# Second mixture of experts on tokens sorted by expert, with the row scatters behind the roots of each step

**Trace summary.** How to read it: one execution, slowest core, us unless ns; L and a number is a source line. 1 busy time by engine, 2 the same in 40 slices (tenths; PEclk the granted TensorE clock), 3 DMA queues, 4 the chain that set the end, 5 groups by cost and what they waited for, 6 DMA issues and landing times.

```text
span 1700.1 us, 30323 instructions
## 1 busy us (share of the span) xinstructions
PE 1358.8 (80%) x9380; PEld 1110.5 (65%) x9380; DVE 1087.6 (64%) x3984; ACT 844.9 (50%) x1857; POOL 511.8 (30%) x476
## 2 busy tenths in 40 slices
PE   3998699998379994566845889888888988888898
PEld 2454345554279994344634888877788887778887
DVE  2466467766535443576435777777787777778766
ACT  1988588888056662111123445445444544544443
POOL 0001533223435553000025232333233233323320
PEclk8999799999689997688855999999899999989999
DMA  2885211000257772123500000000000000000000
GB/s 85 232 242 170 106 39 39 30 19 17 59 175 242 236 222 80 63 94 115 182 19 15 10 19 18 13 18 5 18 18 18 18 13 18 5 18 18 4 5 9
DMA packets 75018, 115.91 MB, mean 68 GB/s; under 512 B 9524, under 2 KB 61414, under 8 KB 74540
## 3 DMA queue, kind: packets, MB, share of 16 engines
q1 hardware_dynamic: 67492, 102.50, 19.5%
q0 software_dynamic: 7168, 11.75, 2.0%
q10 hardware_dynamic: 264, 0.50, 0.1%
HBM read 68.32 MB, written 46.36 MB: 67 GB/s over the span
## 4 chain that ended last, share of the span: by engine, by line
issue 31%; POOL 9%; PE 5%; DVE 3%; ACT 2%; POOLq 0%; DVEq 0%; ACTq 0%
POOL crs L1223 2%; PE bank L1366 2%; POOL acc L1260 1%; PE bank L1374 1%; POOL x L1246 1%; POOL h_all L1248 1%; POOL x L1230 1%; POOL x L1228 1%; POOL h_all L1238 1%; DVE cst L187 1%; DVE h_all L1672 1%; PE bank L1329 0%; DVE cmv L191 0%; DVE xn L1541 0%; PE bank L1338 0%
## 5 line engine op out<-in xcount | busy, mean ns | idle before, releaser
L703 ACT ACTIVATE arena<-hk,hq 128x325 f32<-128x325 f32 x656 | 302.3, 552 | 0.0
L1374 PE MATMUL bank<-wdn,hid 128*128 128x128 f32 x1632 | 244.9, 289 | 23.1 <-DVE h_all L1672 23.1
L1374 PEld LDWEIGHTS bank<-wdn,hid 128*128 128x128 f32 x1632 | 225.8, 203 | 33.2 <-DVE h_all L1672 21.2
L1460 ACT ACTIVATE gate<-bank 128x325 f32<-128x325 f32 x272 | 118.2, 440 | 241.1 <-PE bank L1366 239.9
L1366 PE MATMUL bank<-x_hi,wgu_hi 128*128 128x326 f32 x544 | 204.0, 375 | 30.6 <-DVE hid L1659 29.7
L1659 DVE TENSOR_TENSOR hid<-gate,bank 128x325 f32<-128x325 f32 x272 | 133.6, 492 | 135.1 <-ACT gate L1460 115.6
L1366 PE MATMUL bank<-x_lo,wgu_hi 128*128 128x326 f32 x544 | 176.5, 324 | 0.0
L1366 PE MATMUL bank<-x_hi,wgu_lo 128*128 128x326 f32 x544 | 176.0, 324 | 0.0
L1672 DVE SCALAR_TENSOR_TENSOR h_all<-bank,combm,h_all 128x128 f32 (+1 forms) x576 | 165.2, 342 | 3.7 <-PE bank L1374 3.5
L528 PE MATMUL bank<-arena,wa 128*32 128x325 f32 x1312 | 148.3, 455 | 0.0
L1263 POOL TENSOR_TENSOR grs<-gve,neghalf 128x24 f32<-128x24 f32 x16 | 71.2, 4447 | 236.7 <-DVE gve L1565 236.7
(11 more groups left out here) (269 smaller groups left out, 2855.1 us busy)
## 6 DMA issues: line engine op xcount, KB each, us to landing
arena<-in_w SPq DMA_DIRECT2D x48, 578.0 KB, 3.9
xs_d<-arena SPq DMA_DIRECT2D x21, 1040.0 KB, 13.6
patch<-in_patches SPq DMA_DIRECT2D x16, 454.0 KB
arena<-xs_d SPq DMA_DIRECT2D x48, 130.0 KB
arena<-y_d SPq DMA_DIRECT2D x16, 207.0 KB
o_d<-arena SPq DMA_DIRECT2D x16, 204.0 KB
o_in<-o_d SPq DMA_DIRECT2D x16, 204.0 KB, 2.5
src_d<-arena SPq DMA_DIRECT2D x16, 192.0 KB
```

The lines of the kernel that those rows point to most:

```text
L703: last = nc.scalar.activation(th[:, (NQUAD * b + q) % NQ, n - first, :], hk[:, b % 2, :], ACT.Tanh, bias=hq[:, b % 2, GROUPS[n]:GROUPS[n] ...
L1374: last = nc.tensor.matmul(z_ps[e % 2][:, c * D:(c + 1) * D], hid1[:, e % 3, c * P:(c + 1) * P], wdn[:, e, :], start=True, stop=True)
L1460: nc.scalar.activation(gate[:, e % 2, :], gu_ps[2 * (e % 2)][:, 0:S], ACT.Silu).then_inc(gate_ok.sem, 1)
```

**Starting point.**

| what | value |
|---|---|
| timed runs | 1717.11 us median (1715.0 to 1717.27) |
| the profiled execution | 1701.97 us, span 1700.1 us |
| TensorE matmul busy | 1358.8 us (80%) |
| VectorE busy | 1087.6 us (64%) |
| ScalarE busy | 844.9 us (50%) |
| GpSimd busy | 511.8 us (30%) |
| 1000 to 1200 us: TensorE, VectorE, ScalarE, GpSimd busy | 174.61, 154.31, 94.49, 66.08 us |
| TensorE, clock granted, 1000 to 1200 us | 0.93 of full |
| DMA share, 1000 to 1200 us | 0.05 |

**Computes.**

```python
h = tokens(x, txt)                                   # (16, 325, 128)
h = h + L0_attn(layernorm(h))                        # tanh-scored attention
h = h + L0_ffn(layernorm(h))                         # 8 experts, width 512, top 2
h = h + L1_attn(layernorm(h))                        # retention, 8 heads, decay matrices, then ...
#   o = silu(g) * groupnorm(o) @ wo ; x = ln(src + o)
#   f = ln(gelu(x @ fc1 + b)) @ fc2 + b ; return ln(x + f)
xf = layernorm(h)
shared = swiglu(xf @ shared_gate_up.T) @ shared_down.T
aff = sigmoid(xf @ gate_w.T)                         # 16 experts
idx = top_k(aff + expert_bias, 3)                    # 3 experts of each token
w = aff[idx] / (sum(aff[idx]) + 1e-9)
out = h + shared + sum_k w_k * (swiglu(xf @ gate_up[idx_k].T) @ down[idx_k].T)
```

**Change tried.** The dense mixture goes. The pass over the images (21 steps for 16 images, five stages apart) now holds the group norm, the projection, the feed-forward, the norms, the router and the shared expert, and ends for each image with the row of every token scattered to its three experts' places in a DRAM store: nine indirect DMAs of GpSimd for an image, behind the four roots of the step and ahead of the two residual operations. `place` counts on TensorE where each row goes. Then the 16 experts run on 76 tiles of 256 sorted rows in fp32: the expert's weights and the rows are loaded, and two indirect DMAs of GpSimd store the results of a tile by token and choice. Last, for each image three results are loaded, weighted and added. The root of the group norm moves from GpSimd to ScalarE and a reciprocal of VectorE. The small weights of the block are loaded in one piece during the first layer's attention, and some buffers of the first layer share space with `v_all`.

The core of the diff (the matching old functions are above):

```diff
-BY_ACT = (3, 5, 7, 9)
+K1 = 3
+NS1 = NC * K1
+XW1 = D + 3
+CAP1 = -(-B * S // TM) * TM
+NT1 = (K1 * B * S - E1) // TM + E1
+NJ1 = CAP1 // TM
+NOWHERE1 = B * P * NC * K1
...
+                def weights(i):
+                    e = sp.value_load(widx1[0:1, i:i + 1], min_val=0, max_val=(E1 - 1) * P)
+                    sp.dma_start(w_t[:, i % NW1, :], t["w1"][bass.ds(e, P), :]).then_inc(w1_here[i % NW1].sem, 16)
+                def tokens(i):
+                    r = sp.value_load(xidx1[0:1, i:i + 1], min_val=0, max_val=E1 * CAP1 // 2)
+                    sp.dma_start(x_t[:, i % NW1].rearrange("p j n -> p (j n)"), xs1_pairs[bass.ds(r, P), :]).then_inc(x1_here[i % NW1].sem, 16)
+                sp.wait_ge(tables1_ok.sem, 1)
+                for i in range(NW1):
+                    weights(i)
+                for j, s in enumerate(put1):
+                    sp.wait_ge(s.sem, s.at(len(range(j, B, NX)), 0))
+                for i in range(NW1):
+                    tokens(i)
+                for i in range(NT1 - NW1):
+                    need(sp, goal1_ok, i, 1)
+                    need(sp, xt1_full, i, 1)
+                    tokens(i + NW1)
+                    need(sp, y1_full, i, 1)
+                    weights(i + NW1)
...
+                def results(b):
+                    if b >= NYG:
+                        sp.wait_ge(summed.sem, b - NYG + 1)
+                    sp.dma_start(yg1[0:LAST, b % NYG], y_rows[b, 0:LAST]).then_inc(yg1_here[b % NYG].sem, 16)
+                    sp.dma_start(yg1[LAST:P, b % NYG, :, 0:2 * D], y_rows[b, LAST:P, :, 0:2 * D]).then_inc(yg1_here[b % NYG].sem, 16)
...
+                def scatter(b, first, last):
+                    if not on(b):
+                        return
+                    pool.wait_ge(slot_ok.sem, slot_ok.at(b, 1))
+                    pool.sem_inc(waited.sem, 1)
+                    for n in range(first, last):
+                        rows = ROWS[n // K1]
+                        at = bass.IndirectOffsetOnAxis(ap=slot_u[0:rows, b % NX, n:n + 1], axis=0)
+                        pool.indirect_dma_start(xs1_d, at, xr[0:rows, b % NX, n // K1, :], None).then_inc(put1[b % NX].sem, 16)
+                def residual(b):
+                    if on(b):
+                        hb = h_all[:, b * SP:(b + 1) * SP]
+                        pool.wait_ge(x2_ok.sem, x2_ok.at(b, 1))
+                        nc.gpsimd.tensor_tensor(x3[:], x2[:], n1g.unsqueeze(1).broadcast_to([P, NC, D]), ALU.mult).then_inc(x3_ok.sem, 1)
+                        pool.wait_ge(x3_ok.sem, x3_ok.at(b, 1))
                         nc.gpsimd.tensor_tensor(hb, hb, x3[:].rearrange("p c d -> p (c d)"), ALU.add).then_inc(hx_ok.sem, 1)
...
+                pool.wait_ge(zeroed1.sem, 16 * (NZ1 + 1))
+                for s in range(B + LAG):
+                    f1, f2, g, sc = s - 1, s - 2, s - 3, s - 5
+                    root(g, hve, hrs, hvar_ok, hrstd_ok)
+                    root(f1, ave, ars, avar_ok, arstd_ok)
+                    root(f2, fve, frs, lvar_ok, lrstd_ok)
+                    root(f2, cve, crs, cvar_ok, crstd_ok)
+                    scatter(sc, 0, NS1)
+                    residual(f2)
+                for i in range(NT1):
+                    need(pool, goal1_ok, i, 1)
+                    need(pool, y1_ok, i, 1, waited)
+                    for j in range(2):
+                        at = bass.IndirectOffsetOnAxis(ap=goal1_u[:, i % NYS, j:j + 1], axis=0)
+                        pool.indirect_dma_start(y1_d, at, y_t[:, i % NYS, j * D:(j + 1) * D], None).then_inc(y1_saved[i % NYS].sem, 16)
 
...
+                def place(b):
+                    if on(b):
+                        pe.wait_ge(seen_ok.sem, seen_ok.at(b, 1))
+                        need(pe, place_read, b, 0)
+                        m = pick[:, b % 2].rearrange("p n e -> p (n e)")
+                        nc.tensor.matmul(banks[7][:, 0:NS1 * E1], tri[:], m, start=True, stop=False, skip_group_check=True)
+                        for j in range(1, NS1):
+                            nc.tensor.matmul(banks[7][:, j * E1:NS1 * E1], ones[:], m[:, 0:(NS1 - j) * E1], start=False, stop=False, skip_group_check=True)
+                        nc.tensor.matmul(banks[7][:, 0:NS1 * E1], ones[:], seen[:, b % 2].unsqueeze(1).broadcast_to([P, NS1, E1]), start=False, stop=True,
+                                         skip_group_check=True).then_inc(place_full.sem, 1)
+                for s in range(B + LAG):
+                    f1, f2, g, tk = s - 1, s - 2, s - 3, s - 4
+                    widen(f2, 0)
+                    widen(f2, 1)
+                    turn_out(f1)
+                    widen(f2, 2)
+                    widen(f2, 3)
+                    project(f1)
+                    turn_rows(g)
+                    place(tk)
+                    route(g)
+                    shared_up(g)
+                    narrow(f2)
+                    turn_hat(f1)
+                    turn_back(f1)
+                    shared_down(g)
...
+                def up(i):
+                    pe.wait_ge(w1_here[i % NW1].sem, w1_here[i % NW1].at(i // NW1 + 1, 0))
+                    need(pe, xt1_ok, i, 1)
+                    need(pe, hid1_ok, i, -1)
                     for k in range(2):
...
+                        last = nc.tensor.matmul(banks[2 + i % 2][:, k * TM:(k + 1) * TM], w_t[:, i % NW1, k * F1:(k + 1) * F1], xT_t[:, i % 2, :], start=True, stop=True)
+                    last.then_inc(up1_full.sem, 1)
+                def down(i):
+                    need(pe, hid1_ok, i, 1)
+                    need(pe, y1_ok, i, -1)
+                    for j in range(2):
+                        last = nc.tensor.matmul(banks[4 + i % 2][:, j * D:(j + 1) * D], h_t[:, i % 2, j * P:(j + 1) * P], w_t[:, i % NW1, 2 * F1:], start=True, stop=True)
+                    last.then_inc(y1_full.sem, 1)
+                turn(0)
+                for i in range(NT1 + 1):
+                    if i < NT1:
+                        up(i)
+                    if i + 1 < NT1:
+                        turn(i + 1)
+                    if i >= 1:
+                        down(i - 1)
...
+                for s in range(B + LAG):
+                    z, f1, f2, g = s, s - 1, s - 2, s - 3
+                    gelu(f2, 0)
+                    gelu(f2, 1)
+                    if on(f1):
+                        need(act, wo_full, f1, 0)
+                    copy(f1, oT[:], banks[0][:, 0:SP], oT_full, oT_ok)
+                    gelu(f2, 2)
+                    gelu(f2, 3)
+                    if on(g) and g >= NX:
+                        act.wait_ge(put1[g % NX].sem, put1[g % NX].at(g // NX, 0))
+                    normalise(g, [xr[:, g % NX, c, 0:D] for c in range(NC)], [h1(g, c) for c in range(NC)] if on(g) else None, hrs, hnm, hnm_ok, xr_ok)
+                    gelu_squares(f2)
+                    if on(g):
+                        need(act, gu_full, g, 0)
+                        need(act, rt_full, g, 0)
+                    copy(g, xT[:], banks[4][:, 0:SP], xT_full, xT_ok)
+                    normalise(f1, [x_pre[:, c, :] for c in range(NC)], [x_pre[:, c, :] for c in range(NC)], ars, anm, anm_ok, xhat_ok)
+                    if on(g):
+                        need(act, slot_ok, g - 2, 1)
+                    copy(g, aff[:, g % 2].rearrange("p c e -> p (c e)"), banks[4][:, SP:SP + NC * E1], rt_full, aff_ok, ACT.Sigmoid)
+                    copy(g, gate[:, 0:S], banks[5][:, 0:S], gu_full, silu_ok, ACT.Silu)
+                    gates(z)
+                    turned_hat(f1)
+                    if on(f1):
+                        need(act, x2_mixed, f1, 0)
+                    copy(f1, x1c[:].rearrange("p c d -> p (c d)"), banks[0][:, 0:SP], back_full, x1c_ok)
+                    if on(z):
+                        need(act, gve_ok, z, 0)
+                    copy(z, sq[:], og[:, z % 2], centred, sq_ok, ACT.Square)
+                    normalise(f2, [x2[:, c, :] for c in range(NC)], [x2[:, c, :] for c in range(NC)], crs, cnm, cnm_ok, x2_ok)
+                    copy(z, gsd[:], gve[:], gve_ok, gsd_ok, ACT.Sqrt)
...
+                def residual_stats(b):
+                    if not on(b):
+                        return
+                    dve.wait_ge(hx_ok.sem, hx_ok.at(b, 1))
+                    token_stats([h1(b, c) for c in range(NC)], stats[2], means[2], link)
+                    variance(hve, means[2], hvar_ok)
...
+                for s in range(B + LAG):
+                    z, f1, f2, g, tk = s, s - 1, s - 2, s - 3, s - 4
+                    gated(f1)
+                    choose(tk)
+                    residual_stats(g)
+                    weigh(tk)
+                    shift(g, means[2], hrs, hnm, hrstd_ok, hnm_ok)
+                    add_source(f1)
+                    positions(tk)
+                    centre(z)
+                    shift(f1, means[0], ars, anm, arstd_ok, anm_ok)
+                    wide_stats(f2)
+                    shared_hidden(g)
```

(127 more changed lines are left out.)

901 lines of the change are left out of this document (364 added, 537 removed).

**Effect.** Change in run time: +19.0%.

The changed kernel takes 2040.77 us (median of four runs, 2037.43 to 2047.45), before it is 1716.05 us (four runs, 1712.12 to 1717.27) on the same chip: a ratio of 1.1902, 95% interval 1.1861 to 1.1942. It is slower by 325 us.

A forecast was written before the change was run, and what follows sets the result against it. Three serial parts, led by an in-order chain in the pass: 605 + 12 + 209 + 56 = 882 us for 838, some 8 back, net +36, less 16 for overlap: 1737 us, range 1655 to 1815.

The forecast's parts named there:

- +36 us that the sum gave for the profile: Whole kernel: block of 882 us in place of 838, some 8 us back from setup and early weights; net +36 us.
- The further 16 us taken off for overlap: Whole kernel: 16 us taken off the net +36 us, as some of the chain's links should overlap, giving 1737 us.
- as long as the loads of 0.6 MB each: Last phase, sum of the results: 16 images at about 3.5 us, 56 us, as long as their loads.
- the weights loaded early: Outside the block's three parts: some 8 us come back from these and from setup that no longer follows the heads.
- a chain that repeats every 36 us: Pass without experts: serial links, 22 us to the last root, then scatters and residuals; 13 full steps, 468 us.
- 10 us had been allowed for a falling clock: Pass without experts: 595 us raised to 605, since TensorE idles under the scatters and its clock may fall.
- the narrow product and the squares of the feed-forward with 12 products each, 6.3 us: Feed-forward in a step of the pass: 12 x 0.278 + 12 x 0.248 = 6.3 us.
- Nothing of the next statistics can start under them: End of a pass step: nine scatters, 11.3 us, and two residual operations of 1.01 us run before any next statistics.
- 12 + 209 us: Expert tiles: 76 at 2.75 us, 209 us, plus 12 us to drain the scatters and fill the pipeline.
- The strongest way to the other side: Pass: placing, router and normalising hide, step about 31 us, 13 steps give back 65 us, about 1670 us; faster 0.37.

**Why the prediction was wrong.**

It said 1737 us with a range of 1655 to 1815; the kernel takes 2040.77 us. The direction, slower, was right, the size was not: 325 us instead of 20. Two DMA costs make up most of it, one that was missing from the sum (the clearing of the store) and one that stood there at about a quarter of its size (the loads of the results), and each was removed alone on the chip. In the profiles the kernels are 345.6 us apart. Against the +36 us that the sum gave for the profile, the results are 146 us more, the attention 111 us, the stretch between attention and block 20 us, and the pass 48 us; the tiles are 16 us less. The further 16 us taken off for overlap had no source, and no run shows them.

**Main cause, first part: the results at the end.** The prediction gave the last phase 16 images at 3.5 us, 56 us, "as long as the loads of 0.6 MB each". It took 202.3 us, 146 more. The bytes, 0.5 MB an image, were even fewer than assumed; the rate failed, 53 GB/s with the DMA engines 16% busy. The loads had 69 and 59 partitions. With parts of 64, 64 and 5 partitions, and the same rows and bytes, the phase took 50.4 us at 213 GB/s, and the kernel 1852.75 us, where the changed kernel would take about 2001 us on that chip, by an estimate from its stages. While only the loads of 69 and 59 partitions moved, one packet was in flight for 46% of the time and three for 44%; with the parts of 64 it was 13 or more for 82% of the time. The Trainium skill ("DMA: Bandwidth & Descriptors", in the section on why a DMA increments its semaphore by 16) says that the number of engines is the largest number up to 16 that divides the sizes of the slowest dimensions, and that 127 partitions get one engine. By that rule 69 partitions would get three engines and 59 one. The one and three packets in flight agree with it.

**Main cause, second part: clearing the store of sorted rows.** The prediction did not price it. It counted only a gain for "the weights loaded early" in the first layer's attention. The store has room for every token at every one of 16 experts, 45 MB, and the kernel clears it in 42 DMAs, six in an image, in front of the patch loads. Seven images took some 40 us instead of 23.7, and the attention ended 111.4 us later. With 16 writes of 131 KB instead, the last tanh came at 423.0 us, against 422.3 us before the change and 493.5 us on that chip with all of it in seven images, and the kernel took 1931.48 us, some 70 us less. With all 45 MB spread over eleven images instead of seven the last tanh came at 435.6 us. So the burst costs most of it, 58 of 70 us; the bytes go with the other 12.6 us, and the shared buffers and early weights cost nothing that can be seen.

**The stretch between the attention and the block: not a gain.** The prediction took 8 us off for setup that moves away and weights that load early. The stretch grew by 12.3 us, 2.9 of them between the last copy of the heads and the block's first operation. Cutting the clearing left it as it was (452.6 us). Why it grew stays open.

**The pass without experts: right in kind, 48 us short.** The prediction took it for a chain that repeats every 36 us, 605 us in all; it took 652.7 us. The first five steps took 107 us instead of 85, the 13 full ones 499.5 us instead of 468, the last three 46 instead of 42, and only 10 us had been allowed for a falling clock. TensorE is granted 0.63 of its full clock over the pass, between its two levels of 1.2 and 2.4 GHz, against 0.90 over the block before. It stands idle for 6.3 to 6.9 us of a step ahead of the transposes, waiting for ScalarE's normalising. Full and slow products alternate: the 24 records of the narrow product take 2.84 us in one step and 4.62 us in another, and such steps take 35.4 us (granted clock 0.73) and 39.7 us (0.60). An estimate from these rows: 13 steps of 35.4 us would be 39 us shorter than the 13 measured. The sum priced the narrow product and the squares of the feed-forward with 12 products each, 6.3 us; the trace has 24 of each, overlapping, in 5.4 us of a fast step and 7.2 us of a slow one.

**"Nothing of the next statistics can start under them": half wrong.** Moving the nine scatters into GpSimd's wait for the feed-forward gave 5.5 of 11.9 us in a slow step, since ScalarE's normalising and VectorE's choice of experts had been hidden under them. The pass fell from 651.6 to 593.9 us. The order of roots and scatters in the title is thus a cost of 55 to 58 us, smaller than either of the two above.

**The tiles: near.** 12 + 209 us were forecast and 205.0 measured. GpSimd's scatters, 0.96 + 0.30 us each, set the rate of 2.53 us for a tile; the forecast had 2.75.

**The strongest way to the other side** was a step of 31 us. It did not come: even with the scatters out of the way a step took 34.1 us.

With the three costs taken away together (the clearing cut back, the results in even parts, the scatters moved) the kernel takes 1722.05 us, 1.1% slower than the kernel before beside it. That kernel clears only tiles named by a list made from this data; with the clearing spread instead, it would take some 13 us more, by an estimate from the 12.6 us above. So without the two DMA costs, and with the scatters moved, sorted experts are about an even trade here: a block of 838 us becomes a pass of 594 us, tiles of 204 us and results of 50 us, 848 us. Over the block TensorE's busy time falls from 699 to 596 us, but the pass alone lasts 594 us, with TensorE busy for 454 of them at a granted clock of 0.60. What stays open is how much of the pass the clock alone costs: no run held it up.

**What to carry to other kernels.**

Price every DMA that a sorted or padded layout brings, its clearing included: bytes over the stretch in which they are issued, against what the queue has been seen to move (here 170 to 220 GB/s), and ask what stands behind it in the same queue. Look at the partition count of every large load; where it is like 69 or 59 here, split it at 64, and take a low DMA share beside a stalled queue as the sign of it. When work leaves an engine that was busy throughout, ask what stays serial: here the experts had filled the waits of the small work, and without them the small work alone took 78% of the old block's time (652.7 of 838.1 us).

**What the runs had not been expected to show.**

- The changed kernel's attention, bound by DMA writes, ended at 533.7 us on one chip, and with the same clearing at 493.5 to 493.8 and at 484.8 us on two others, while the kernel before differs by 0.8% (1716.05, 1704.37 and 1701.98 us). The size of the clearing's cost is thus 62 to 111 us, by the chip.
- The DMA right behind a load of 59 partitions held SyncE's queue for 7.5 to 10.6 us while the DMA engines were 16% busy, whether it was a load or a store; the loads of 59 partitions themselves took at most 1.02 us of it, and a load of 64 took 0.5 us.
- The kernel before already loads its first mixture's results in parts of 69 and 59 partitions (207 and 118 KB for an image), in a stage that takes about 9.5 us an image. Its trace, which was there to read beforehand, shows the same sign, a store held for 6.27 us right behind the load of 59 partitions (L384). Whether an even split would shorten that stage too was not tried.

```profile
739.48 1.02 SPq L384 DMA_DIRECT2D arena<-y_d  x1
740.54 6.27 SPq L393 DMA_DIRECT2D src_d<-arena  x1
```
